# Alternating a pair's two graphs along the rows of a split convolution's operands

## The chip, the cores and the metric

The kernel runs on one core of a Trainium2 chip. The metric is device time in microseconds, from the program's start to its end, as the median of several runs. TensorE multiplies matrices, VectorE and ScalarE work elementwise, GpSimd does elementwise work too, and SyncE issues the loads and stores.

## The reference, cut to what matters

There are 32 graphs of 256 nodes with 128 features. Each goes through two layers with a residual: a graph convolution with a normalised adjacency, and then a unit with a convolution along the nodes, a distance-weighted message sum and GRU gates. The change touches only the convolution along the nodes (17 taps, 128 x 128 each) and the sum behind it:

```python
xc = jnp.transpose(x, (0, 2, 1))
h = _bn(_conv1d(xc, conv1_w, 0), bn1_g, bn1_b, bn1_m, bn1_v)
h = jax.nn.relu(h)
h = _bn(_conv1d(h, conv2_w, 8), bn2_g, bn2_b, bn2_m, bn2_v)
x_conv = jnp.transpose(jax.nn.relu(h + xc), (0, 2, 1))
...
gi = x_in @ w_ih.T + b_ih
gh = x @ w_hh.T + b_hh
```

x here is the normalised input of the layer, and x_in is x_conv beside the message sum.

## The kernel before

The graphs go in 16 pairs, and a step h works on several pairs at once: the first layer of pair h + 1, the first convolution (`first_conv`), distances and messages of pair h, and the gates of pair h - 2. The order on each engine is written out by hand in a function `step` per engine; `sweep` runs it for h = 2 to 16, four steps to a turn of the loop. q is the parity of the step. Engines wait for one another by semaphores.

Values that TensorE multiplies in the format fp32r are split into a high and a low part, so each product takes three matmuls (hi x hi, lo x hi, hi x lo, L333 to L335).

The 17-tap convolution is not computed tap by tap. The nodes of a graph are taken by four phases (node 4j + f), and the product is built from sums and differences of phases. `own_conv` (60 matmuls, L414) and `shared_conv` (63 matmuls, L442) each work on two pairs, that is four graphs, at a time: own_conv in odd steps (q = 1), shared_conv in the even step that follows. One matmul takes 64 positions of each of four graphs, 256 columns. Its moving operand starts at tap t within the row of each graph:

```python
c1_hi = sb("c1_hi", [P, 4, 4, ROW], F32R)    # phase, graph, position
last = pe.matmul(ps_own[p][:, z * N:(z + 1) * N].rearrange("p (g j) -> p g j", g=4),
                 w(...), c1_parts[part == 2][:, p + 2 * z, :, t:t + QPH], ...)
```

Here QPH is 64 and ROW is 68. The operands are made so: ScalarE writes the high part of the first convolution's result (`c1_hi`, L705) and the whole of it (`c1`, L708); GpSimd makes the low part (`split_c1`, L1317) and adds phases in `add_pairs` (L1306, L1308, L1311), five sums for each pair; ScalarE and GpSimd split these (`sums_hi`, L692, and `sums_lo`, L1325).

VectorE puts the results together: `add_h` (L1071, two instructions per two pairs, in odd steps) adds the layer's input hT, taken by phases, to own_conv's result; `add_own_t` (L1080) and `add_shared` (L1088) add the other parts in even steps; `join` (L1097, one instruction per pair) adds the two and puts the nodes back in order, in `cr`. ScalarE and VectorE split cr (L697, L1055) for the gates.

In an odd step VectorE's order is: finish the output of pair h - 3 (L1044), message bias (L1064), `residual0` (L901, which waits for TensorE's project, L365), statistics (L869 to L884), the mask (L1051), statistics of the next input (L875 to L884), join, add_h, `split_h` (L915, the low part of the next pair's hT), and then the split of cr. On TensorE project stands behind the first 14 matmuls of own_conv. The gate product ps_z behind the messages (L477) waits for hT_lo of split_h; its bank is the one that split_h reads. In an even step join stands behind add_shared, and there is no add_h.

Of the kernel before, what the change touches and what calls it, by code (L numbers as in the profile page):

```python
# [26 lines left out]
P = 128  # L27
# [24 lines left out]
def build_program(nc, x, adj, w0_in, w1_in, w2_in, wms_in, wih_in, whh_in, cols_in, rows_in, bse_in, y):  # L52
# [21 lines left out]
    QPH = N // 4  # L74
# [9 lines left out]
    with ExitStack() as ctx:  # L84
# [85 lines left out]
        sums_hi = sb("sums_hi", [P, 5, 4, ROW], F32R)  # L170
        sums_lo = sb("sums_lo", [P, 5, 4, ROW], F32R)
# [154 lines left out]
        def _(pe):  # L326
# [68 lines left out]
            def own_conv(h, a, b):  # L395

                k = 0
                for part in range(3):
                    for p in range(2):
                        for z in range(2):  # L400
                            for t in range(A0):
                                if a <= k < b:
# [21 lines left out]
            def shared_conv(h, a, b):  # L424

                k = 0
                for out, at, signal, taps_of in ((ps_own_t[:, 0:N], OWN_T, 0, AT), (ps_own_t[:, N:COLS], OWN_T + AT * P, 1, AT),
                                                 (ps_sum_t, SUM_T, 4, AT),
                                                 (ps_sum[:, 0:N], SUM, 2, S0), (ps_sum[:, N:COLS], SUM + S0 * P, 3, S1)):
                    for part in range(3):  # L430
                        for t in range(taps_of):
                            if a <= k < b:
# [7 lines left out]
                                if k == OWN_TS:  # L440
                                    pe.wait_ge(own_added, h)
                                last = pe.matmul(out.rearrange("p (g j) -> p g j", g=4),  # L442
                                                 w(w_lo if part == 1 else w_hi, at + t * P),
                                                 sums_parts[part == 2][:, signal, :, t:t + QPH],
# [203 lines left out]
        def _(act):  # L648
# [41 lines left out]
            def split_sums(n, q):  # L690
                act.wait_ge(sums_ready, n + 1)
                act.activation(sums_hi[:, :, 2 * q:2 * q + 2, 1:SROW], sums[:, :, :, 0:SROW - 1],  # L692
                               ACT.Copy).then_inc(sums_hi_ready, 1)
# [6 lines left out]
            def c1_parts(n, q, exact):  # L700
# [164 lines left out]
        def _(dve):  # L865
# [90 lines left out]
            for part in (c1_hi, c1_lo):  # L956
                for at in (0, 2 + QPH):
                    dve.memset(part[:, :, :, at:at + 2].bitcast(F32), 0.0).then_inc(consts_ready, 1)
# [3 lines left out]
            for part in (sums_hi, sums_lo):  # L962
                for at, pad in ((0, 1), (SROW, ROW - SROW)):
                    dve.memset(part[:, :, :, at:at + pad].bitcast(F32), 0.0).then_inc(consts_ready, 1)
# [127 lines left out]
            def join(h, n, q):  # L1092
# [148 lines left out]
        def _(pool):  # L1241
# [59 lines left out]
            def add_pairs(n, q):  # L1301
# [3 lines left out]
                first, rows_of = (C1ROW, 2), (4, SROW)  # L1305
                pool.tensor_tensor(sums[:, 0:2], nodes(q, 2, (1, 2), first, rows_of), nodes(q, 4, (1, 2), first, rows_of),  # L1306
                                   ALU.add).then_inc(pair_sums_ready, 1)
                pool.tensor_tensor(sums[:, 2:4], nodes(q, 1, (2, 2), first, rows_of), nodes(q, 2, (2, 2), first, rows_of),  # L1308
                                   ALU.add).then_inc(pair_sums_ready, 1)
                pool.wait_ge(pair_sums_ready, 2 * (n + 1))  # L1310
                pool.tensor_tensor(sums[:, 4, :, 0:SROW - 1], sums[:, 2, :, 1:SROW], sums[:, 3, :, 0:SROW - 1],  # L1311
                                   ALU.add).then_inc(sums_ready, 1)

            def split_c1(n, q):

                pool.wait_ge(c1_ready, n + 1)
                pool.tensor_tensor(c1_lo[:, :, 2 * q:2 * q + 2, 2:2 + QPH],  # L1317
                                   c1[q][:, :, C1PAD:C1PAD + N].rearrange("p b (j f) -> p f b j", f=4),
                                   c1_hi[:, :, 2 * q:2 * q + 2, 2:2 + QPH].bitcast(F32),
# [84 lines left out]
```

## Time and profile before

| what | us |
|---|---|
| median of 3 runs | 410.57 (409.25 to 411.88) |
| the profiled execution | 409.95 |
| its span, first to last instruction | 408.1 |
| TensorE matmul busy | 373.5 (92%) |
| VectorE busy | 302.9 (74%) |
| ScalarE busy | 252.9 (62%) |
| GpSimd busy | 167.0 (41%) |
| TensorE's share of the chain that ended last | 79% |
| mean granted TensorE clock | 0.966 of full speed |

The span is what the trace covers; 1.85 us of the execution's time lie around it. The chain is followed back from the last instruction: at each step to what released it, or to the instruction before it on its engine. Matmuls are pipelined: the duration of one (0.29 us for 256 columns) is longer than the time from its start to the next one's start, and several in a row are priced by the latter. The same holds for VectorE's instructions in a row.

### The profile page before, as it was taken

To read this page: it belongs to the slowest core of one execution; us is meant where nothing else is said; L and a number is where in the kernel's file an instruction comes from. 1 tells how busy PE (TensorE), PEld (TensorE's weight loads), DVE (VectorE), ACT (ScalarE), POOL (GpSimd) and SP (SyncE) were. 2 spreads that over 40 slices of the span, in tenths; PEclk is the share of its full clock that TensorE was granted. 3 is DMA by queue.
4 is the path that set the end of the run, shared out by engine and by line. 5 is a ranking of instruction groups with operands and counts; after the bars stand their busy time and mean duration, and the time that the engine had idled before them with its cause. 6 is when DMAs were issued, how large, how long until landed. Compare 5 with 4: busy or idle time off the path is not lost.

```text
span 408.1 us, 7123 instructions
## 1 busy us (share of the span) xinstructions
PE 373.5 (92%) x2376; PEld 338.9 (83%) x2376; DVE 302.9 (74%) x796; ACT 252.9 (62%) x565; POOL 167.0 (41%) x187
## 2 busy tenths in 40 slices
PE   5676934999999999999999999999999999999993
PEld 5465923999989898989899998989898989988972
DVE  4389769677978687858787697858785888566665
ACT  2537565485858767676758585776767675663242
POOL 2713654643716182534534471617253453231000
PEclk9697995999999999999999999999999999999997
DMA  6630202001203030303021020303030000000001
GB/s 196 222 94 1 77 0 79 1 2 31 74 2 104 0 105 2 104 2 100 4 73 29 22 81 0 103 0 103 0 105 0 27 0 27 1 28 0 27 0 51
DMA packets 26938, 19.15 MB, mean 47 GB/s; under 512 B 1440, under 2 KB 26656, under 8 KB 26784
## 3 DMA queue, kind: packets, MB, share of 16 engines
q1 hardware_dynamic: 26096, 18.55, 15.0%
q10 hardware_dynamic: 816, 0.27, 0.3%
q8 instruction: 14, 0.23, 0.2%
q14 instruction: 12, 0.10, 0.1%
HBM read 14.62 MB, written 4.19 MB: 46 GB/s over the span
## 4 chain that ended last, share of the span: by engine, by line
PE 79%; DVE 9%; POOL 5%; issue 2%; ACT 2%; DMA 2%; ACTq 0%; DVEq 0%; POOLq 0%
PE psum L442 15%; PE psum L414 13%; PE psum L333 8%; PE psum L334 8%; PE psum L335 8%; PE psum L477 7%; PE psum L356 6%; PE psum L365 3%; PE psum L389 3%; PE psum L346 3%; PE psum L467 2%; DMA bse<-in_bse 2%; PE psum L377 2%; POOL roots L1246 1%; PE psum L371 1%
## 5 line engine op out<-in xcount | busy, mean ns | idle before, releaser
L1317 POOL TENSOR_TENSOR c_lo<-c,c_hi 128x512 fp32r<-128x512 f32 x16 | 24.9, 1557 | 100.9 <-DVE k_node L948 100.9
L1060 DVE TENSOR_TENSOR nmp_lo<-psum,nmp_hi 128x512 fp32r<-128x512 f32 x16 | 11.1, 692 | 41.2 <-ACT nmp_hi L742 41.2
L1246 POOL TENSOR_TENSOR roots<-powers,minus_half 128x8 f32<-128x8 f32 x16 | 30.8, 1924 | 23.0 <-ACT adjT L661 14.0
L1325 POOL TENSOR_TENSOR sums_lo<-sums,sums_hi 128x650 fp32r<-128x650 f32 x16 | 25.4, 1586 | 34.1 <-ACT sums_hi L692 34.1
L718 ACT ACTIVATE kL<-psum 32x256 fp32r<-32x256 f32 x32 | 12.0, 376 | 42.8 <-PE psum L457 42.4
L667 ACT ACTIVATE h<-X,shift,scale 128x128 f32<-128x128 f32 x64 | 26.3, 483 | 14.8 <-POOL shift L1250 14.8
L356 PE MATMUL psum<-adjT,h 128*128 128x256 f32 x128 | 32.1, 396 | 3.3 <-ACT h L667 3.3
L333 PE MATMUL psum<-hT_hi,w_hi 128*128 128x512 f32 x64 | 29.7, 464 | 4.2 <-DVE hT_lo L915 4.2
L477 PE MATMUL psum<-kern,msg 128*128 128x256 f32 x128 | 30.9, 385 | 1.7 <-DVE kern L1051 1.7
L442 PE MATMUL psum<-sums_hi,w_hi 128*128 128x256 f32 x168 | 29.9, 296 | 0.0
L442 PE MATMUL psum<-sums_hi,w_lo 128*128 128x256 f32 x168 | 29.8, 288 | 0.0
L356 PEld LDWEIGHTS psum<-adjT,h 128*128 128x128 f32 x128 | 24.3, 199 | 6.4 <-issue 3.5
L1259 POOL TENSOR_TENSOR rstd<-power,minus_half 128x4 f32<-128x4 f32 x16 | 16.3, 1017 | 32.1 <-DVE power L884 32.1
L477 PEld LDWEIGHTS psum<-kern,msg 128*128 128x128 f32 x128 | 24.5, 193 | 5.9 <-issue 2.2
L414 PE MATMUL psum<-c_hi,w_hi 128*128 128x256 f32 x160 | 27.3, 316 | 1.7 <-issue 0.9
L442 PE MATMUL psum<-sums_lo,w_hi 128*128 128x256 f32 x168 | 27.5, 288 | 0.0
L335 PE MATMUL psum<-hT_lo,w_hi 128*128 128x512 f32 x64 | 25.7, 402 | 0.0
L334 PE MATMUL psum<-hT_hi,w_lo 128*128 128x512 f32 x64 | 25.7, 402 | 0.0
L414 PEld LDWEIGHTS psum<-c_hi,w_hi 128*128 128x128 f32 x160 | 23.1, 206 | 2.9 <-issue 1.6
L661 ACT ACTIVATE adjT<-psum 128x256 f32<-128x256 f32 x64 | 23.3, 371 | 3.2 <-PE psum L346 3.2
L1051 DVE TENSOR_TENSOR kern<-kern,adjT 128x512 f32<-128x512 f32 x32 | 22.9, 755 | 2.6 <-ACT kern L728 2.6
L742 ACT ACTIVATE nmp_hi<-psum 128x512 fp32r<-128x512 f32 x16 | 9.5, 596 | 24.4 <-PE psum L335 22.3
(159 smaller groups left out, 1110.8 us busy)
## 6 DMA issues: line engine op xcount, KB each, us to landing
ADJ<-in_adj SPq DMA_DIRECT2D x32, 256.0 KB, 3.0
X<-in_x SPq DMA_DIRECT2D x15, 256.0 KB, 3.7
out_y<-stretch_a SPq DMA_DIRECT2D x15, 256.0 KB, 2.3
stretch_a<-in_w SPq DMA_DIRECT2D x1, 1088.0 KB, 7.4
w_f<-in_wih SPq DMA_DIRECT2D x1, 384.0 KB, 4.8
X<-in_x ACTq DMA_DIRECT2D x1, 256.0 KB, 3.6
out_y<-stretch_a SPq DMA_DIRECT2D x2, 128.0 KB, 1.8
w_f<-in_whh SPq DMA_DIRECT2D x1, 192.0 KB, 4.2
```

The lines of the kernel that those rows point to most:

```text
L333: pe.matmul(out, lh, rh, start=first, stop=False)
L334: pe.matmul(out, ll, rh, start=False, stop=False)
L335: return pe.matmul(out, lh, rl, start=False, stop=last)
L356: last = pe.matmul(out[:, b * N:(b + 1) * N], h0[:, b * NT + mt, :], adjT[d][:, b, mt, :], start=mt == 0, stop=mt == NT - 1)
L414: last = pe.matmul(ps_own[p][:, z * N:(z + 1) * N].rearrange("p (g j) -> p g j", g=4), w(w_lo if part == 1 else w_hi, OWN + ((z * 2 + p) * ...
L442: last = pe.matmul(out.rearrange("p (g j) -> p g j", g=4), w(w_lo if part == 1 else w_hi, at + t * P), sums_parts[part == 2][:, signal, :, ...
L477: last = pe.matmul(ps_nmp[:, b * N:(b + 1) * N], msg[:, b * NT + mt, :], edges[:, b, mt, :], start=mt == 0, stop=mt == NT - 1)
L661: act.activation(adjT[d][:, b, mt, :], banks[b][:, mt * N:(mt + 1) * N], ACT.Copy, accum_out=powers0[:, 1, t:t + 1]).then_inc(adjT_copied, 1)
L667: last = act.activation(h0[:, t, :], X[q][:, t, :], ACT.Relu, scale=scale0[:, t:t + 1], bias=shift0[:, t:t + 1])
L1246: pool.tensor_tensor(roots0[q][:], powers0[:], minus_half[:], ALU.pow).then_inc(roots0_ready, 1)
L1317: pool.tensor_tensor(c1_lo[:, :, 2 * q:2 * q + 2, 2:2 + QPH], c1[q][:, :, C1PAD:C1PAD + N].rearrange("p b (j f) -> p f b j", f=4), c1_hi[: ...
L1325: pool.tensor_tensor(sums_lo[:, :, 2 * q:2 * q + 2, 1:SROW], sums[:, :, :, 0:SROW - 1], sums_hi[:, :, 2 * q:2 * q + 2, 1:SROW].bitcast(F32 ...
```

## The change

The two graphs of a pair now alternate along the rows of c1_hi, c1_lo, sums, sums_hi and sums_lo: the row holds (position, graph) with the graph innermost. A matmul's moving operand becomes two pieces (one for each pair) of 128 contiguous elements, and its result in PSUM has the two graphs alternating too. ScalarE and GpSimd write the operands in the new order with as many instructions as before. VectorE takes the graphs apart again: add_h reads hT with the two graphs alternating and is cut into four instructions per call (two pairs, two halves of the phases), and join is cut into one instruction per graph.

```diff
-        c1_hi = sb("c1_hi", [P, 4, 4, ROW], F32R)
-        c1_lo = sb("c1_lo", [P, 4, 4, ROW], F32R)
-        sums = sb("sums", [P, 5, 2, SROW])
+        c1_hi = sb("c1_hi", [P, 4, 2, ROW, 2], F32R)
+        c1_lo = sb("c1_lo", [P, 4, 2, ROW, 2], F32R)
+        sums = sb("sums", [P, 5, SROW, 2])
...
-                                        ps_own[p][:, z * N:(z + 1) * N].rearrange("p (g j) -> p g j", g=4),
+                                        ps_own[p][:, z * N:(z + 1) * N].rearrange("p (q j b) -> p q j b", q=2, b=2),
...
-                                        c1_parts[part == 2][:, p + 2 * z, :, t:t + QPH],
+                                        c1_parts[part == 2][:, p + 2 * z, :, t:t + QPH, :],
...
-                                                 sums_parts[part == 2][:, signal, :, t:t + QPH],
+                                                 sums_parts[part == 2][:, signal, :, t:t + QPH, :],
...
-                    act.activation(c1_hi[:, :, 2 * q:2 * q + 2, 2:2 + QPH], ps_c1.rearrange("p (b j f) -> p f b j", b=2, f=4),
+                    act.activation(c1_hi[:, :, q, 2:2 + QPH, :], ps_c1.rearrange("p (b j f) -> p f j b", b=2, f=4),
...
             def add_h(h, d, p):
 
                 dve.wait_ge(own_done, h + p)
-                dve.scalar_tensor_tensor(out=own[:, p], in0=ps_own[p].rearrange("p (r c) -> p r c", r=2), scalar=bn_scale[:, 1:2],
-                                         in1=hT[:, d - 1:d + 1].rearrange("p q (c r f) -> p f r (q c)", r=2, f=2)[:, p],
-                                         op0=ALU.mult, op1=ALU.add).then_inc(own_added, 1)
+                for k in range(2):
+                    at_h = hT[:, d - 1 + k].rearrange("p (b j r f) -> p f r j b", b=2, r=2, f=2)
+                    for r in range(2):
+                        c = slice(k * 2 * QPH, (k + 1) * 2 * QPH)
+                        last = dve.scalar_tensor_tensor(out=own[:, p, r, c].rearrange("p (j b) -> p j b", b=2),
+                                                        in0=ps_own[p][:, r * N:(r + 1) * N][:, c].rearrange("p (j b) -> p j b", b=2),
+                                                        scalar=bn_scale[:, 1:2], in1=at_h[:, p, r],
+                                                        op0=ALU.mult, op1=ALU.add)
+                last.then_inc(own_added, 1)
...
-                c = slice(q * 2 * QPH, (q + 1) * 2 * QPH)
-                dve.tensor_tensor(cr.rearrange("p (c r f) -> p r f c", r=2, f=2),
-                                  shared[:, :, c].unsqueeze(2).broadcast_to([P, 2, 2, 2 * QPH]),
-                                  own[:, :, :, c].rearrange("p f r c -> p r f c"), ALU.add).then_inc(cr_ready, 1)
+                for b in range(2):
+                    c = slice(q * 2 * QPH + b, (q + 1) * 2 * QPH, 2)
+                    last = dve.tensor_tensor(cr[:, b * N:(b + 1) * N].rearrange("p (j r f) -> p r f j", r=2, f=2),
+                                             shared[:, :, c].unsqueeze(2).broadcast_to([P, 2, 2, QPH]),
+                                             own[:, :, :, c].rearrange("p f r j -> p r f j"), ALU.add)
+                last.then_inc(cr_ready, 1)
...
-                pool.tensor_tensor(sums[:, 0:2], nodes(q, 2, (1, 2), first, rows_of), nodes(q, 4, (1, 2), first, rows_of),
+                pool.tensor_tensor(sums[:, 0:2], nodes(q, 2, (1, 2), rows_of, graphs), nodes(q, 4, (1, 2), rows_of, graphs),
...
-                                   c1[q][:, :, C1PAD:C1PAD + N].rearrange("p b (j f) -> p f b j", f=4),
+                                   c1[q][:, :, C1PAD:C1PAD + N].rearrange("p b (j f) -> p f j b", f=4),
```

On VectorE, in an odd step (h = 3), from the statistics of the next input (L884, after the change L885) to the split of cr (L1055, then L1056). stretch_b holds own, shared and cr. Before:

```order
L884 TENSOR_TENSOR powers<-parts 128x4 [waits stats0_ready]
L1097 TENSOR_TENSOR stretch_b<-stretch_b 128x4x128 [waits own_t_added,shared_ready]
L1071 SCALAR_TENSOR_TENSOR stretch_b<-psum,bn_scale,hT 128x512 [waits own_done,cr_ready]
L1071 SCALAR_TENSOR_TENSOR stretch_b<-psum,bn_scale,hT 128x512 [waits own_done]
L915 SCALAR_TENSOR_TENSOR hT_lo<-psum,hT_hi 128x512 [waits hT_ready]
L1055 SCALAR_TENSOR_TENSOR xc_lo<-stretch_b,xc_hi 128x512 [waits xc_hi_ready]
```

After:

```order
L885 TENSOR_TENSOR powers<-parts 128x4 [waits stats0_ready]
L1105 TENSOR_TENSOR stretch_b<-stretch_b 128x4x64 [waits own_t_added,shared_ready]
L1105 TENSOR_TENSOR stretch_b<-stretch_b 128x4x64
L1076 SCALAR_TENSOR_TENSOR stretch_b<-psum,bn_scale,hT 128x128 [waits own_done,cr_ready]
L1076 SCALAR_TENSOR_TENSOR stretch_b<-psum,bn_scale,hT 128x128 x3
L1076 SCALAR_TENSOR_TENSOR stretch_b<-psum,bn_scale,hT 128x128 [waits own_done]
L1076 SCALAR_TENSOR_TENSOR stretch_b<-psum,bn_scale,hT 128x128 x3
L916 SCALAR_TENSOR_TENSOR hT_lo<-psum,hT_hi 128x512 [waits hT_ready]
L1056 SCALAR_TENSOR_TENSOR xc_lo<-stretch_b,xc_hi 128x512 [waits xc_hi_ready]
```

join is now two instructions and add_h eight instead of two; the order of the work, what waits and for what are the same, and the write of hT_lo stands behind ten instructions instead of three. TensorE's, ScalarE's and GpSimd's instructions keep their number and order.

## Rows read from the trace of the kernel before

**Rows 1.** Busy time by engine in one pair of steps: stretch, length, engines (instructions), clock, DMA.

```profile
201.30:245.60 44.30, 44.30 (x293) 40.84 (x292) 34.88 (x94) 31.29 (x72) 20.29 (x22) 1.00 0.16 47
```

**Rows 2.** Chain of waits, an even and an odd step: start us, us, what.

```profile
211.67 1.95 PE psum L442 x16
...
216.98 2.08 PE psum L442 x17
...
219.50 0.24 PE psum L333
...
222.28 1.73 PE psum L477 x8
...
234.02 1.94 PE psum L414 x16
...
236.50 1.95 PE psum L414 x16
```

**Rows 3.** Groups by line and form: shapes, count, busy us, mean ns, idle before.

```profile
L1071 DVE SCALAR_TENSOR_TENSOR stretch_b<-psum,bn_scale,hT 128x512 f32<-128x512 f32 x16 | 17.4, 1126 | 0.2
...
L901 DVE SCALAR_TENSOR_TENSOR RES<-psum,roots,xb 128x128 f32<-128x128 f32 x44 | 12.4, 345 | 10.8 <-PE psum L365 8.9 <-issue 1.9
...
L1080 DVE SCALAR_TENSOR_TENSOR stretch_b<-psum,bn_scale,stretch_b 128x512 f32<-128x512 f32 x16 | 11.3, 745 | 0.3 <-issue 0.3
```

**Rows 4.** VectorE's timeline in an odd step: start us, us, instruction.

```profile
233.84 1.12 DVE L901 SCALAR_TENSOR_TENSOR RES<-psum,roots,xb 128x128 f32<-128x128 f32 x4 [0.47 <-PE psum L365]
...
235.91 0.17 DVE L875 TENSOR_TENSOR parts<-stats 128x8 f32<-128x8 f32 x1
...
239.96 1.33 DVE L878 TENSOR_SCALAR mean<-parts 128x4 f32<-128x4 f32 x1
...
241.56 1.08 DVE L1097 TENSOR_TENSOR stretch_b<-stretch_b 128x512 f32<-128x512 f32 x1
242.68 2.17 DVE L1071 SCALAR_TENSOR_TENSOR stretch_b<-psum,bn_scale,hT 128x512 f32<-128x512 f32 x2
244.76 0.70 DVE L915 SCALAR_TENSOR_TENSOR hT_lo<-psum,hT_hi 128x512 fp32r<-128x512 f32 x1
```

**Rows 5.** Timeline: hT_lo and the weight load behind it, odd, odd, even step.

```profile
200.51 0.69 DVE L915 SCALAR_TENSOR_TENSOR hT_lo<-psum,hT_hi 128x512 fp32r<-128x512 f32 x1
...
201.25 0.19 PEld L333 LDWEIGHTS psum<-hT_hi,w_hi 128*128 128x128 f32 x1
...
245.58 0.19 PEld L333 LDWEIGHTS psum<-hT_hi,w_hi 128*128 128x128 f32 x1
...
221.44 0.69 DVE L915 SCALAR_TENSOR_TENSOR hT_lo<-psum,hT_hi 128x512 fp32r<-128x512 f32 x1 [0.41 <-ACT hT L829]
...
223.63 0.19 PEld L333 LDWEIGHTS psum<-hT_hi,w_hi 128*128 128x128 f32 x1
```

**Rows 6.** Timeline of GpSimd and, for comparison, of VectorE, odd and even steps.

```profile
231.73 1.56 POOL L1317 TENSOR_TENSOR c_lo<-c,c_hi 128x512 fp32r<-128x512 f32 x1 [6.08 <-DVE k_node L948]
...
234.95 0.47 POOL L1311 TENSOR_TENSOR sums<-sums 128x130 f32<-128x130 f32 x1
...
239.78 1.49 POOL L1325 TENSOR_TENSOR sums_lo<-sums,sums_hi 128x650 fp32r<-128x650 f32 x1
...
241.80 2.22 POOL L1246 TENSOR_TENSOR roots<-powers,minus_half 128x8 f32<-128x8 f32 x1 [0.53 <-DVE powers L884]
...
214.27 1.41 DVE L1080 SCALAR_TENSOR_TENSOR stretch_b<-psum,bn_scale,stretch_b 128x512 f32<-128x512 f32 x2
...
218.98 1.65 POOL L1246 TENSOR_TENSOR roots<-powers,minus_half 128x8 f32<-128x8 f32 x1 [2.02 <-ACT adjT L661]
...
219.95 1.08 DVE L1097 TENSOR_TENSOR stretch_b<-stretch_b 128x512 f32<-128x512 f32 x1
```

**Rows 7.** Timeline at start-up: add_h of h = 1, and TensorE's wait behind it.

```profile
65.13 2.13 DVE L1071 SCALAR_TENSOR_TENSOR stretch_b<-psum,bn_scale,hT 128x512 f32<-128x512 f32 x2
...
71.61 0.77 PE L477 MATMUL psum<-kern,msg 128*128 128x256 f32 x1 [0.22 <-DVE kern L1051]
```

More of the change, by code:

```diff
@@ L166, in build_program @@
         c1 = [sb(f"c1_{q}", [P, 2, C1ROW]) for q in range(2)]
-        c1_hi = sb("c1_hi", [P, 4, 4, ROW], F32R)
-        c1_lo = sb("c1_lo", [P, 4, 4, ROW], F32R)
-        sums = sb("sums", [P, 5, 2, SROW])
-        sums_hi = sb("sums_hi", [P, 5, 4, ROW], F32R)
-        sums_lo = sb("sums_lo", [P, 5, 4, ROW], F32R)
+        c1_hi = sb("c1_hi", [P, 4, 2, ROW, 2], F32R)
+        c1_lo = sb("c1_lo", [P, 4, 2, ROW, 2], F32R)
+        sums = sb("sums", [P, 5, SROW, 2])
+        sums_hi = sb("sums_hi", [P, 5, 2, ROW, 2], F32R)
+        sums_lo = sb("sums_lo", [P, 5, 2, ROW, 2], F32R)
         shared_t = part_of(stretch_b, 0)[:, 0:N]
@@ L441, in shared_conv @@
                                     pe.wait_ge(own_added, h)
-                                last = pe.matmul(out.rearrange("p (g j) -> p g j", g=4),
+                                last = pe.matmul(out.rearrange("p (q j b) -> p q j b", q=2, b=2),
                                                  w(w_lo if part == 1 else w_hi, at + t * P),
-                                                 sums_parts[part == 2][:, signal, :, t:t + QPH],
+                                                 sums_parts[part == 2][:, signal, :, t:t + QPH, :],
                                                  start=part == 0 and t == 0, stop=part == 2 and t == taps_of - 1)
@@ L691, in split_sums @@
                 act.wait_ge(sums_ready, n + 1)
-                act.activation(sums_hi[:, :, 2 * q:2 * q + 2, 1:SROW], sums[:, :, :, 0:SROW - 1],
+                act.activation(sums_hi[:, :, q, 1:SROW, :], sums[:, :, 0:SROW - 1, :],
                                ACT.Copy).then_inc(sums_hi_ready, 1)
@@ L957, in _ @@
                 for at in (0, 2 + QPH):
-                    dve.memset(part[:, :, :, at:at + 2].bitcast(F32), 0.0).then_inc(consts_ready, 1)
+                    dve.memset(part[:, :, :, at:at + 2, :].bitcast(F32), 0.0).then_inc(consts_ready, 1)
             for part in c1:
@@ L963, in _ @@
                 for at, pad in ((0, 1), (SROW, ROW - SROW)):
-                    dve.memset(part[:, :, :, at:at + pad].bitcast(F32), 0.0).then_inc(consts_ready, 1)
+                    dve.memset(part[:, :, :, at:at + pad, :].bitcast(F32), 0.0).then_inc(consts_ready, 1)
             for at in (0, TAPS + 1):
@@ L1304, in add_pairs @@
                     pool.wait_ge(sums_lo_ready, n)
-                first, rows_of = (C1ROW, 2), (4, SROW)
-                pool.tensor_tensor(sums[:, 0:2], nodes(q, 2, (1, 2), first, rows_of), nodes(q, 4, (1, 2), first, rows_of),
+                graphs, rows_of = (C1ROW, 2), (4, SROW)
+                pool.tensor_tensor(sums[:, 0:2], nodes(q, 2, (1, 2), rows_of, graphs), nodes(q, 4, (1, 2), rows_of, graphs),
                                    ALU.add).then_inc(pair_sums_ready, 1)
-                pool.tensor_tensor(sums[:, 2:4], nodes(q, 1, (2, 2), first, rows_of), nodes(q, 2, (2, 2), first, rows_of),
+                pool.tensor_tensor(sums[:, 2:4], nodes(q, 1, (2, 2), rows_of, graphs), nodes(q, 2, (2, 2), rows_of, graphs),
                                    ALU.add).then_inc(pair_sums_ready, 1)
                 pool.wait_ge(pair_sums_ready, 2 * (n + 1))
-                pool.tensor_tensor(sums[:, 4, :, 0:SROW - 1], sums[:, 2, :, 1:SROW], sums[:, 3, :, 0:SROW - 1],
+                pool.tensor_tensor(sums[:, 4, 0:SROW - 1, :], sums[:, 2, 1:SROW, :], sums[:, 3, 0:SROW - 1, :],
                                    ALU.add).then_inc(sums_ready, 1)
@@ L1316, in split_c1 @@
                 pool.wait_ge(c1_ready, n + 1)
-                pool.tensor_tensor(c1_lo[:, :, 2 * q:2 * q + 2, 2:2 + QPH],
-                                   c1[q][:, :, C1PAD:C1PAD + N].rearrange("p b (j f) -> p f b j", f=4),
-                                   c1_hi[:, :, 2 * q:2 * q + 2, 2:2 + QPH].bitcast(F32),
+                pool.tensor_tensor(c1_lo[:, :, q, 2:2 + QPH, :],
+                                   c1[q][:, :, C1PAD:C1PAD + N].rearrange("p b (j f) -> p f j b", f=4),
+                                   c1_hi[:, :, q, 2:2 + QPH, :].bitcast(F32),
                                    ALU.subtract).then_inc(c1_lo_ready, 1)
@@ L1324, in split_sums @@
                 pool.wait_ge(sums_hi_ready, n + 1)
-                pool.tensor_tensor(sums_lo[:, :, 2 * q:2 * q + 2, 1:SROW], sums[:, :, :, 0:SROW - 1],
-                                   sums_hi[:, :, 2 * q:2 * q + 2, 1:SROW].bitcast(F32),
+                pool.tensor_tensor(sums_lo[:, :, q, 1:SROW, :], sums[:, :, 0:SROW - 1, :],
+                                   sums_hi[:, :, q, 1:SROW, :].bitcast(F32),
                                    ALU.subtract).then_inc(sums_lo_ready, 1)
```

## The prediction

> **What bounds the kernel now.** I first read the busy time of one pair of steps, then the chain of waits, and then the timeline of each engine around the lines that the diff touches. In the middle of the run TensorE is busy without a gap: 44.30 of 44.30 us in one pair of steps (an even and an odd one), while VectorE is busy 34.88 and GpSimd 20.29 [rows 1]. The chain of waits there is TensorE from end to end. So a microsecond saved on TensorE counts, unless another engine, now just in time, becomes late.
>
> One is just in time. In an odd step VectorE has an unbroken run of work from L901, which TensorE's project releases (233.84), to L915, which writes hT_lo [rows 4]. TensorE's next use of hT_lo, the weight load of L333 for ps_z, waits for it. In one odd step hT_lo ends at 200.51 + 0.69 = 201.20 and the load starts at 201.25; in the next it ends at 244.76 + 0.70 = 245.46 and the load starts at 245.58 [rows 4, 5]. The margin is 0.05 to 0.12 us; I take 0.08. In an even step hT_lo ends at 221.44 + 0.69 = 222.13 for a load at 223.63, a margin of 1.5 us [rows 5]. There are six odd steps of this kind (h = 3, 5, ..., 13; h = 15 has no split_h). Both functions that the diff cuts into more instructions, join and add_h, stand in this run of work ahead of hT_lo.
>
> **The change on TensorE.** The count and size of the convolutions' matmuls stay: 480 of own_conv (L414) and 504 of shared_conv (L442), 256 columns each. What changes is the moving operand: four pieces of 64 elements that begin at element t become two pieces of 128 that begin at element 2t. What one costs now: L442 takes 1.95 / 16 = 0.1219 and 2.08 / 17 = 0.1224 us, so 122.1 ns; L414 takes 1.94 / 16 and 1.95 / 16, so 121.6 ns [rows 2]. What pieces can cost at most is read from operands in one piece. The twelve matmuls L333 to L335 of 512 contiguous columns from 219.50 to 222.28 take 2.78 / 12 = 0.2317 us [rows 2], or 115.8 ns for 256 columns. So the pieces cost 6.3 ns in L442 and 5.8 in L414. No row has two pieces of 128. Bounds: nothing goes, or the whole 6.3 and 5.8 go. With half as many pieces I take half: 3.2 and 2.9 ns. A farther row would give more: L477 streams 256 plain fp32 columns in 1.73 / 8 = 0.216 us [rows 2]; if that is two passes, one takes 108 ns, 14 below L442.
>
> Sum on TensorE: eight even steps (h = 2 to 16) of 63 matmuls, 8 x 63 x 3.2 = 1.61 us. Of an odd step's 60 matmuls, 14 stand ahead of project and bring VectorE's run forward: 6 x 14 x 2.9 = 0.24. The other 46 (0.13 us) only make TensorE arrive earlier at the load that waits, so they are lost if hT_lo is late. The own_conv of h = 1 and of h = 15 bring 60 x 2.9 = 0.17 each. Together 2.2 us.
>
> **The change on VectorE.** add_h was two instructions of 512 elements and becomes eight of 128. Two L1071 take 2.17 us, one 1.126, so from start to start 1.04 [rows 3, 4]. To price the pieces I split an instruction into a fixed part and a part per element. Contiguous ones of the same kind (out of PSUM, with a scalar operand): four L901 of 128 take 1.12 us, one 0.345, so (1.12 - 0.345) / 3 = 0.258 from start to start [rows 3, 4]; two L1080 of 512 take 1.41, one 0.745, so 0.665 [rows 3, 6]. That is (0.665 - 0.258) / 384 = 1.06 ns per element and 0.122 us fixed. L1071 reads hT at every fourth element, and its (1.04 - 0.122) / 512 = 1.79 ns per element is what this costs. The new in1 alternates between the two graphs, 1 KB apart, and advances 16 bytes per pair. That order is in no row. Bounds: 1.06 (as contiguous, 8 x 0.258 = 2.06, nothing added) and 2.52 (the surcharge doubled, 8 x 0.445 = 3.56, 1.48 added). I take 1.79, since still no element stands beside the one before: 8 x (0.122 + 0.229) = 2.81 against 2.08, so +0.73 us.
>
> join becomes two instructions of 256, with the same writes at every fourth element and reads now at every second. One more fixed part: +0.12 us.
>
> By the Trainium skill ("SBUF — State Buffer", section "SBUF: two separate sides"), SBUF is read in lines of 16 bytes, and full bandwidth needs two accesses to a line. L1071's 1.79 against 1.06 ns agrees. By that rule add_h's new in1 costs 1.79 still, as taken, and join's new reads, two to a line, cost nothing more. Counted in such lines, one third of the matmuls' surcharge would stay instead of half; TensorE would gain about 2.9 us instead of 2.2 and the time would be 412.4.
>
> **What lies behind what.** In an odd step hT_lo comes 0.73 + 0.12 = 0.85 us later after project. The margin hides 0.08, so TensorE stands for 0.77 us more, 6 x 0.77 = 4.6 us. Behind the waiting load TensorE holds the rest of the gates and the next step's first_conv. VectorE idles for TensorE further on, so nothing is made up. In even steps the 0.12 of join lies inside the 1.5 us. At start-up the two L1071 of add_h(1) take 65.13 to 67.26, in VectorE's run up to the mask for which TensorE's L477 at 71.61 waits [rows 7]: +0.73.
>
> ScalarE and GpSimd keep their instruction counts. The strided operand of c1_hi's split, of split_c1 and of add_pairs still has no two neighbours in a row; I cost these at nothing. On GpSimd the four instructions from 231.73 to 234.95 + 0.47 = 235.42 have cover up to 235.91, when VectorE's next instruction with two SBUF inputs (L875) starts [rows 4, 6]: 0.49 us. Without it VectorE's run is held: L878 (239.96, 1.33 us for 4 elements) ends at 241.29 just behind GpSimd's L1325 (239.78 + 1.49 = 241.27) [rows 4, 6].
>
> Sum: 4.6 + 0.73 - 2.2 = +3.1 us. The profiled execution took 409.95 (a span of 408.1 and 1.85 around it), 0.6 below the median of 410.57. 409.95 + 3.1 = **413.1 us**.
>
> **The rivals.**
> - *VectorE's pieces cost no more than contiguous ones* (this ends on the other side). At 1.06 ns per element add_h adds nothing, and a step loses only 0.12 - 0.08 = 0.04 us. The time is 409.95 + 0.24 - 2.2 = 408.0. Break-even lies at 6 x (x + 0.12 - 0.08) + x = 2.2, so where add_h grows by x = 0.28 us, or 1.33 ns per element. For it: the two reads of a pair come from places far apart, which may overlap. Against: L1071.
> - *The matmuls gain the whole surcharge or more.* With 6.3 and 5.8 ns they gain 4.4 us, so 410.9. With 108 ns each, 9.9 us, so 405.4. For it: L477. Against: even contiguous fp32r operands take 115.8.
> - *The matmuls gain nothing*, the change not doing what it says: 409.95 + 4.6 + 0.73 = 415.3. For it: 0.4 to 0.5 ns per column is already near the contiguous rate.
> - *GpSimd's inputs, now in runs of two, become slower* and hold VectorE's L875. It decides from 0.49 us per odd step on. At one and a half times the price the four instructions (3.69 us) grow by 1.8, 1.3 beyond the cover. Half of this gives 413.1 + 6 x 0.65 = 417.0. Against: no two elements were neighbours before either.
> - *GpSimd slips in between join's two halves.* Its L1246 starts at 241.80, while join runs [rows 4, 6]; if it took hold after the first half, the second would wait for the rest of its 1.65 us, at most some 1.5: 413.1 + 6 x 1.5 = 422. Against: in an even step L1097 starts at 219.95, while L1246 runs from 218.98 for 1.65, and takes its usual 1.08 [rows 6]. The Trainium skill ("SBUF — State Buffer", section "Who interferes with whom") says that the first of the two engines holds the shared port for its whole instruction when a VectorE instruction has two SBUF inputs. By that rule L1097 should have waited at 219.95; the trace does not agree for L1246, though for L1325 and L878 it does.
>
> **How the numbers follow.** Chances: the forecast (412 to 414.6) 0.42; cheap pieces on VectorE 0.20; a larger gain on TensorE 0.11; no gain 0.10; slower GpSimd 0.12; GpSimd between the halves 0.05. One per cent is about what a measurement of this kernel tells from no change, so the limits are 406.5 and 414.7. Faster takes the upper half of the larger gain and the cases in which cheap pieces and a larger gain meet: 0.14. Slower takes no gain, both GpSimd cases and the edge of the forecast: 0.31. The rest, 0.55, is no change. The range from 406.5 to 418 leaves out the largest gain below and GpSimd between the halves above.
>
> **What would show it.** Right: L442 and L414 near 119 ns from start to start; eight instructions of add_h in about 2.8 us, 0.35 apart; the weight load of L333 after the messages of odd steps standing some 0.6 to 0.9 us behind the last load of L477, and right behind hT_lo; even steps shorter by 0.2 us. Wrong: add_h's pieces 0.26 apart (cheap pieces), matmuls at 122 (no gain) or below 116 (more gain), L875 of an odd step held by GpSimd's sums (slower GpSimd), or a second half of join over 1 us long (the port).

## The result, and the profile after

The changed kernel takes 415.3 us (median of 10 runs, 412.5 to 417.4) against 410.25 for the kernel before in the same comparison: a ratio of 1.011 (95% interval 1.0074 to 1.0147). A second comparison gave 415.1 us and 1.0134 (1.0099 to 1.017). So it is 1.1 to 1.3% slower, where 413.1 us, in a range of 406.5 to 418, was forecast. The profiled execution took 412.58 us, close to the forecast, but it is one of the kernel's quickest. What lies between is a finding below.

The page's first and fourth parts (busy time, and the chain of waits by engine and line):

```profile
span 410.5 us, 7187 instructions
PE 375.7 (92%) x2376; PEld 338.3 (82%) x2376; DVE 309.4 (75%) x860; ACT 253.7 (62%) x565; POOL 168.9 (41%) x187
PE 62%; DVE 25%; issue 5%; POOL 4%; ACT 2%; DMA 1%; ACTq 0%; DVEq 0%; POOLq 0%
```

The chain's share that runs through TensorE fell from 79% to 62%. VectorE now has 25%. Where it enters is seen in one pair of steps, by busy time (columns as in [rows 1]) and then by the chain of waits:

```profile
202.65:247.38 44.73, 44.47 (x291) 40.62 (x291) 35.52 (x102) 31.22 (x71) 20.28 (x22) 1.00 0.16 47
```

```profile
199.01 2.98 DVE stretch_b L1076 x8
201.99 0.61 DVE hT_lo L916
202.65 0.50 PE psum L334
...
212.92 1.93 PE psum L443 x16
...
215.40 1.93 PE psum L443 x16
...
218.19 2.05 PE psum L443 x17
```

Before, TensorE was busy 44.30 of 44.30 us. Now it is busy 44.47 of 44.73; since the ends of matmuls are modelled, this shows only part of the wait, which the weight loads below show whole. The chain leaves TensorE at the weight load of L334 and goes through hT_lo into the eight pieces of add_h. L443 takes 1.93 / 16 = 120.6 ns from start to start, against 122.1 [rows 2]. VectorE in that odd step, by the timeline:

```profile
235.03 1.12 DVE L902 SCALAR_TENSOR_TENSOR RES<-psum,roots,xb 128x128 f32<-128x128 f32 x4 [0.47 <-PE psum L366]
237.09 0.17 DVE L876 TENSOR_TENSOR parts<-stats 128x8 f32<-128x8 f32 x1
...
241.14 1.21 DVE L879 TENSOR_SCALAR mean<-parts 128x4 f32<-128x4 f32 x1
...
242.61 1.09 DVE L1105 TENSOR_TENSOR stretch_b<-stretch_b 128x256 f32<-128x256 f32 x2
243.74 2.99 DVE L1076 SCALAR_TENSOR_TENSOR stretch_b<-psum,bn_scale,hT 128x128 f32<-128x128 f32 x8
246.64 0.68 DVE L916 SCALAR_TENSOR_TENSOR hT_lo<-psum,hT_hi 128x512 fp32r<-128x512 f32 x1
```

The run from L902 to hT_lo takes 246.64 - 235.03 = 11.61 us, against 10.92 [rows 4]. add_h takes 246.64 - 243.74 = 2.90 (0.363 per piece), against 2.08. join takes 1.13, as before (1.12), though it is two instructions now. L879 takes 1.21, against 1.33. TensorE's weight loads (the timeline of the loads) show the wait:

```profile
202.65 0.19 PEld L334 LDWEIGHTS psum<-hT_hi,w_hi 128*128 128x128 f32 x1 [0.66 <-DVE hT_lo L916]
...
224.82 0.19 PEld L334 LDWEIGHTS psum<-hT_hi,w_hi 128*128 128x128 f32 x1
...
247.38 0.19 PEld L334 LDWEIGHTS psum<-hT_hi,w_hi 128*128 128x128 f32 x1 [0.66 <-DVE hT_lo L916]
```

In all six odd steps this load starts 0.05 us behind the end of hT_lo, and 0.85 to 0.95 us behind the last load of L478, which it follows at 0.22 in even steps. From load to load an odd step takes 247.38 - 224.82 = 22.56 us (before: 245.58 - 223.63 = 21.95) and an even step 224.82 - 202.65 = 22.17 (before: 223.63 - 201.25 = 22.38 [rows 5]). So a pair takes 0.4 us more. The first load of this kind (h = 2) comes at 90.72 us before and at 90.51 now. From it to the end of the span the traces take 317.39 and 319.98 us: 2.6 us more.

GpSimd in the same odd step (the rows that answer to L1317, L1311, L1325 and L1246 of before), and its two larger additions by line and form:

```profile
232.92 1.57 POOL L1326 TENSOR_TENSOR c_lo<-c,c_hi 128x512 fp32r<-128x512 f32 x1 [6.22 <-DVE k_node L949]
...
236.58 0.42 POOL L1320 TENSOR_TENSOR sums<-sums 128x130 f32<-128x130 f32 x1
...
240.96 1.36 POOL L1334 TENSOR_TENSOR sums_lo<-sums,sums_hi 128x650 fp32r<-128x650 f32 x1
242.85 1.76 POOL L1255 TENSOR_TENSOR roots<-powers,minus_half 128x8 f32<-128x8 f32 x1 [0.54 <-DVE powers L885]
```

```profile
L1315 POOL TENSOR_TENSOR sums<-c 128x264 f32<-128x264 f32 x16 | 18.5, 1158 | 0.0
...
L1317 POOL TENSOR_TENSOR sums<-c 128x264 f32<-128x264 f32 x16 | 15.0, 939 | 0.0
```

The four instructions ahead of VectorE's L876 took 3.69 us before [rows 6]. From L1326's start at 232.92 to 236.58 + 0.42 = 237.00 they now take 4.08. L876 starts at 237.09, so 0.09 us of the cover of 0.49 is left, and nothing is held. L1334 is shorter (1.36 against 1.49 [rows 6]). It ends at 242.32, and L879, which ended just behind it before too, at 242.35.

### The profile page after: what moved, and what is told of

Read it like the earlier page. It is cut to its first block, busy times and chain, and to the rows that moved or that the text cites. A ratio compares the mean times of both kernels' runs of the same rounds, so it can differ in the third digit from the quotient of the medians.

```text
span 410.5 us, 7187 instructions
## 1 busy us (share of the span) xinstructions
PE 375.7 (92%) x2376; PEld 338.3 (82%) x2376; DVE 309.4 (75%) x860; ACT 253.7 (62%) x565; POOL 168.9 (41%) x187
## 4 chain that ended last, share of the span: by engine, by line
PE 62%; DVE 25%; issue 5%; POOL 4%; ACT 2%; DMA 1%; ACTq 0%; DVEq 0%; POOLq 0%
PE psum L443 15%; PE psum L334 7%; PE psum L336 7%; PE psum L335 7%; PE psum L357 6%; DVE stretch_b L1076 5%; PE psum L478 5%; PE psum L415 4%; DVE stats L870 3%; PE psum L366 3%; PE psum L390 3%; DVE RES L902 2%; DVE parts L876 2%; DVE kern L1052 2%; PE psum L378 2%
## 5 line engine op out<-in xcount | busy, mean ns | idle before, releaser
L1326 POOL TENSOR_TENSOR c_lo<-c,c_hi 128x512 fp32r<-128x512 f32 x16 | 25.2, 1576 | 108.6 <-DVE k_node L949 108.6
L1334 POOL TENSOR_TENSOR sums_lo<-sums,sums_hi 128x650 fp32r<-128x650 f32 x16 | 24.3, 1519 | 34.3 <-ACT sums_hi L693 34.3
L1255 POOL TENSOR_TENSOR roots<-powers,minus_half 128x8 f32<-128x8 f32 x16 | 28.2, 1765 | 23.0 <-ACT adjT L662 12.9
L334 PE MATMUL psum<-hT_hi,w_hi 128*128 128x512 f32 x64 | 29.2, 457 | 5.9 <-DVE hT_lo L916 5.9
L478 PE MATMUL psum<-kern,msg 128*128 128x256 f32 x128 | 31.7, 392 | 2.6 <-DVE kern L1052 2.6
L478 PEld LDWEIGHTS psum<-kern,msg 128*128 128x128 f32 x128 | 24.8, 195 | 6.9 <-issue 3.0
L443 PE MATMUL psum<-sums_hi,w_hi 128*128 128x256 f32 x168 | 29.6, 293 | 0.0
L443 PE MATMUL psum<-sums_hi,w_lo 128*128 128x256 f32 x168 | 29.5, 286 | 0.0
L415 PE MATMUL psum<-c_hi,w_hi 128*128 128x256 f32 x160 | 26.9, 312 | 1.7 <-issue 0.9
L443 PE MATMUL psum<-sums_lo,w_hi 128*128 128x256 f32 x168 | 27.3, 286 | 0.0
L415 PEld LDWEIGHTS psum<-c_hi,w_hi 128*128 128x128 f32 x160 | 22.7, 204 | 2.9 <-issue 1.6
```

What stands on the lines that cost most here:

```text
L334: pe.matmul(out, lh, rh, start=first, stop=False)
L443: last = pe.matmul(out.rearrange("p (q j b) -> p q j b", q=2, b=2), w(w_lo if part == 1 else w_hi, at + t * P), sums_parts[part == 2][:, s ...
L478: last = pe.matmul(ps_nmp[:, b * N:(b + 1) * N], msg[:, b * NT + mt, :], edges[:, b, mt, :], start=mt == 0, stop=mt == NT - 1)
L1255: pool.tensor_tensor(roots0[q][:], powers0[:], minus_half[:], ALU.pow).then_inc(roots0_ready, 1)
L1326: pool.tensor_tensor(c1_lo[:, :, q, 2:2 + QPH, :], c1[q][:, :, C1PAD:C1PAD + N].rearrange("p b (j f) -> p f j b", f=4), c1_hi[:, :, q, 2:2 ...
L1334: pool.tensor_tensor(sums_lo[:, :, q, 1:SROW, :], sums[:, :, 0:SROW - 1, :], sums_hi[:, :, q, 1:SROW, :].bitcast(F32), ALU.subtract).then_ ...
```

## The experiments

**The changed kernel again**, with no edit.

> The changed kernel once more, unaltered. Its profiled execution took 412.58 us (before: 409.95), but the median of its runs is 415.3 (before: 410.25), so 2.4 us more apart than the two traces are. If the trace taken so far is typical of the kernel, the new one shows the same steps: about 0.43 us more per pair of steps, and the median comes nearer to 413. If it is one of the kernel's quick executions, the new median stays near 415, and a trace of such an execution should show where the other 2 to 3 us lie (start-up, or more waiting per odd step).

Measured: 415.12 us, ratio 1.0134. Its profiled execution took 413.86 us. The steps are nearly those of the first trace (odd ones 22.56 to 22.64, even ones 22.12 to 22.16 us), and the load of h = 2 comes at 91.94 us instead of 90.51, so the difference lies at start-up. There L478, the messages behind the mask of h = 1, took 3.75 us for eight matmuls, where it took 1.96 in the first trace. The chain of waits of the first trace and of this one:

```profile
72.08 1.96 PE psum L478 x8
```

```profile
71.58 3.75 PE psum L478 x8
```

The granted clock explains it. Busy time in the first 2 us of these matmuls, in the first trace and in this one (the third number from the end is the clock):

```profile
72.00:74.00 2.00, 1.93 (x9) 1.75 (x10) 1.20 (x1) 0.00 (x0) 2.00 (x1) 1.00 0.00 0
```

```profile
72.00:74.00 2.00, 2.00 (x6) 1.55 (x6) 0.71 (x1) 0.00 (x0) 1.91 (x1) 0.50 0.00 0
```

At 0.50 TensorE runs at the lower level (1.2 GHz), at 1.00 at the upper (2.4 GHz). In both executions it had stood still for several microseconds behind hT_lo and the distances.

**The pieces alone**: the kernel before, add_h and join cut as in the change, the old layout kept.

```diff
-                dve.scalar_tensor_tensor(out=own[:, p], in0=ps_own[p].rearrange("p (r c) -> p r c", r=2), scalar=bn_scale[:, 1:2],
-                                         in1=hT[:, d - 1:d + 1].rearrange("p q (c r f) -> p f r (q c)", r=2, f=2)[:, p],
-                                         op0=ALU.mult, op1=ALU.add).then_inc(own_added, 1)
+                for k in range(2):
+                    at_h = hT[:, d - 1 + k].rearrange("p (c r f) -> p f r c", r=2, f=2)
+                    for r in range(2):
+                        c = slice(k * 2 * QPH, (k + 1) * 2 * QPH)
+                        last = dve.scalar_tensor_tensor(out=own[:, p, r, c], in0=ps_own[p][:, r * N:(r + 1) * N][:, c],
+                                                        scalar=bn_scale[:, 1:2], in1=at_h[:, p, r],
+                                                        op0=ALU.mult, op1=ALU.add)
+                last.then_inc(own_added, 1)
```

(and join in two, one graph each.)

> The kernel before with VectorE's pieces alone: add_h in eight instructions of 128 and join in two of 256, the layout and the matmuls as before. Theory (the pieces make hT_lo late in six odd steps): a piece about 0.35 us, eight about 2.8 to 2.9 against 2.08, the weight load behind the messages of an odd step 0.7 to 0.75 us later against the one before it, 6 x 0.72 = 4.3 us, and 0.8 at start-up: +5.1, ratio about 1.012. No gain in even steps. Rival (the layout is what costs, through GpSimd's slower sums or TensorE): within 0.3% of before. Rival (the alternation of the graphs in hT makes the pieces dear): a piece of 128 here takes clearly under 0.35 us, near 0.26, and the time stays within 1 us of before.

Measured: 414.05 us, ratio 1.0112 (1.007 to 1.0154). VectorE's timeline of an odd step, and the weight load behind it:

```profile
243.84 1.07 DVE L1103 TENSOR_TENSOR stretch_b<-stretch_b 128x256 f32<-128x256 f32 x2
244.95 2.90 DVE L1075 SCALAR_TENSOR_TENSOR stretch_b<-psum,bn_scale,hT 128x128 f32<-128x128 f32 x8
247.76 0.70 DVE L915 SCALAR_TENSOR_TENSOR hT_lo<-psum,hT_hi 128x512 fp32r<-128x512 f32 x1
```

```profile
248.50 0.19 PEld L333 LDWEIGHTS psum<-hT_hi,w_hi 128*128 128x128 f32 x1 [0.70 <-DVE hT_lo L915]
```

Eight pieces take 247.76 - 244.95 = 2.81 us, 0.351 each, as the theory had it. Odd steps take 22.60 to 22.67 us, even ones 22.22 to 22.25. So even steps lose 0.1 us without any gain of the matmuls: from a load that had to wait to the second matmul behind it 0.34 us pass, where 0.45 passed before, so a little of the wait is made up. The pieces by themselves make the kernel about as slow as the whole change does, and the rivals that blame the layout or the alternation in hT fall.

**The layout alone**: the changed kernel with add_h and join of the kernel before. All the work is there, but the result has its nodes and graphs in another order.

> The changed kernel with add_h and join as they were before (two instructions of 512, one of 512); the result then has its nodes and graphs in another order, all the work is there. Theory: the matmuls keep what they gained (0.12 us per even step in the trace, 8 x 0.12 = 1.0 us, and 6 x 14 x 1.5 ns = 0.1 ahead of project, 0.2 in the convolutions that nothing follows), and hT_lo is no later than before: -1.3 us, ratio about 0.997. The four instructions of GpSimd ahead of L876 take 0.37 us more than before, with a cover of 0.49, so they hold nothing. Rival (GpSimd's sums hold VectorE): L876 of an odd step stands behind L1320, and the time is at or above that of before. Rival (the gain of the matmuls is only a lower start of the gates): no difference at all, 1.000.

Measured: 408.8 us, ratio 0.997 (0.9949 to 0.9991). VectorE's timeline and the weight load of an odd step:

```profile
239.75 1.20 DVE L879 TENSOR_SCALAR mean<-parts 128x4 f32<-128x4 f32 x1
...
242.35 2.17 DVE L1072 SCALAR_TENSOR_TENSOR stretch_b<-psum,bn_scale,hT 128x512 f32<-128x512 f32 x2
244.44 0.68 DVE L916 SCALAR_TENSOR_TENSOR hT_lo<-psum,hT_hi 128x512 fp32r<-128x512 f32 x1
```

```profile
245.35 0.19 PEld L334 LDWEIGHTS psum<-hT_hi,w_hi 128*128 128x128 f32 x1
```

The load waits for nothing: hT_lo ends at 244.44 + 0.68 = 245.12, 0.23 us ahead of it. Odd steps take 21.93 us, even ones 22.26 to 22.30, together 0.1 less than before. From the load of h = 2 to the end the trace takes 316.45 us, 0.9 less than before's 317.39. So the layout does save TensorE time; the medians put 1.2 us (0.3%) on it, the trace somewhat less. GpSimd's slower sums hold nothing.

**add_h of odd steps moved** behind split_h and split_xc, in the changed kernel.

```diff
                 if q == 1 and exists(n):
                     join(h - 1, n, 1)
-                if q == 1 and exists(h):
-                    if exists(n):
-                        dve.wait_ge(cr_ready, n + 1)
-                    add_h(h, d, 0)
-                    add_h(h, d, 1)
...
                 if exists(n):
                     split_xc(n)
+                if q == 1 and exists(h):
+                    if exists(n):
+                        dve.wait_ge(cr_ready, n + 1)
+                    add_h(h, d, 0)
+                    add_h(h, d, 1)
                 if exists(h):
                     split_nmp(h, q)
```

> The changed kernel with add_h of odd steps moved behind split_h and split_xc on VectorE, into the 1.8 us in which VectorE waits for ScalarE's nmp_hi. Nothing else is altered; add_h of start-up stays. Theory: hT_lo no longer stands behind add_h, TensorE never waits for it in odd steps (the weight load follows the last load of L478 at its own pace), so the 0.6 us per odd step goes and what the matmuls gained stays: before + 0.8 (start-up) - 1.3 = about 409.5, ratio to before 0.999, and 3 to 5 us under the changed kernel. Rival (add_h in its new place makes split_nmp, rg and the gates behind them late): a new wait of 0.5 to 1 us per odd step, and the time stays at 413 to 416. Rival (the loss is not in the wait for hT_lo): no change against the changed kernel.

Measured: 411.37 us, ratio 1.0032 (1.0007 to 1.0057). VectorE's timeline in an odd step:

```profile
245.34 0.69 DVE L916 SCALAR_TENSOR_TENSOR hT_lo<-psum,hT_hi 128x512 fp32r<-128x512 f32 x1 [0.85 <-ACT hT L830]
245.95 0.68 DVE L1056 SCALAR_TENSOR_TENSOR xc_lo<-stretch_b,xc_hi 128x512 fp32r<-128x512 f32 x1
246.55 2.98 DVE L1076 SCALAR_TENSOR_TENSOR stretch_b<-psum,bn_scale,hT 128x128 f32<-128x128 f32 x8
250.03 0.69 DVE L1061 TENSOR_TENSOR nmp_lo<-psum,nmp_hi 128x512 fp32r<-128x512 f32 x1 [0.51 <-ACT nmp_hi L743]
```

hT_lo no longer stands behind add_h, and the 2.9 us of add_h fit in front of nmp_hi with 0.51 us to spare. Steps take 21.92 and 22.26 us, as expected, and the wait is gone. The total was expected at 409.5 and is 1.9 us more. Since the steps are right, the rest is at start-up, where add_h(1) still stands ahead of the mask: L478 took 3.67 us for the eight matmuls behind that mask here. The next runs test that.

**add_h moved at start-up too**, in the changed kernel (after_both), in the kernel before (before_both), and at start-up alone in the changed kernel (after_start).

```diff
-            add_h(1, 1, 0)
-            add_h(1, 1, 1)
             split_rest()
             mask(1, 1)
             split_gates()
+            add_h(1, 1, 0)
+            add_h(1, 1, 1)
```

> The changed kernel with add_h moved in both places: in odd steps behind split_h and split_xc (as in the run after_moved), and at start-up behind the mask and the weights' split. Theory: the steps go as in after_moved (21.92 and 22.26 us from load to load of L334, 0.13 less per pair than before's 21.95 and 22.36), and at start-up the mask comes 2.9 us earlier on VectorE, of which TensorE can use at most the 1.04 us that L478 waited: together 0.5 to 1.5 us under after_moved's 411.4, so about 410.3, ratio to before 0.998 to 1.001. Rival (TensorE's clock at start-up, not VectorE's work, sets when the first even step begins): no change against after_moved.

Measured: 408.48 us, ratio 0.9969 (0.9945 to 0.9994). Its median is the lowest of all, under both kernels, and 2.9 us under after_moved's (2.6 by the ratios, as the two were measured in different comparisons). The rival falls, and the gain at start-up is larger than the 1.04 us that was expected at most.

> The kernel before with the same two moves of add_h and nothing else. Theory: before's odd steps lose nothing to hT_lo (its margin of 0.05 to 0.13 us is not negative), so the moves bring nothing there, and at start-up L477 waited 0.22 us for the mask: ratio 0.998 to 1.000, steps of 21.95 and 22.36 as before. Then what after_both is better by is the matmuls' gain alone. Rival (add_h's place costs before something too): over 0.5% faster than before.

Measured: 408.72 us, ratio 0.998 (0.9959 to 1.000); odd steps of 21.93, even ones of 22.35 us. In the steps the new layout is worth 44.28 - 44.20 = 0.08 us per pair (after_both: 21.92 and 22.28). The medians of the two kernels differ by 0.24 us, which these runs don't tell apart.

> The changed kernel with only the add_h of start-up moved behind the mask and the weights' split; odd steps as in the changed kernel. Theory: 0.5 to 1.5 us under the changed kernel (start-up), 413.8 to 414.8 where that is at 415.2, ratio to before about 1.010; the odd steps still wait 0.6 us. Rival (what lies between the profiled execution of the changed kernel and its median comes from the clock at start-up, and add_h's length there decides it): 2 us or more under the changed kernel.

Measured: 413.25 us, ratio 1.0084 (1.0055 to 1.0114), 1.9 us under the changed kernel's median (1.1 to 2.1 by the ratios): between theory and rival, which these runs don't separate. Odd steps still wait (22.62 us).

Together: after_start and after_both move all eight pieces (2.9 us) from ahead of the mask, and the medians fall by 1.9 and 2.9 us. What the longer add_h alone costs there is read from layout_only and after_moved, of one comparison: their steps are alike (44.20 and 44.18 us per pair), as is the time from the load of h = 2 to the end (316.45 and 316.24), and add_h(1) is two instructions in the first and eight pieces in the second. The medians are 408.8 and 411.37, so the 0.8 us of growth costs about 2.6. Their traces show 2.2 us of it (that load comes at 90.81 and 93.04). From the first messages (54.91 and 55.13) to those behind the mask 16.93 and 17.75 us pass, which is the growth itself. From there to the load it is 18.97 and 20.16: 1.2 us more. In both traces no matmul runs between 60 and 62 us, and the granted clock falls to the lower level at about 62.6; it comes back at 72.83 in layout_only and at 76.33 in after_moved. The chain of waits of layout_only, after_moved and after_both:

```profile
71.84 2.46 PE psum L478 x8
```

```profile
72.88 3.67 PE psum L478 x8
```

```profile
68.77 1.90 PE psum L478 x8
```

Over the traces, the eight matmuls of L478 (or L477) behind the mask take 1.90 to 2.60 us in all five kernels where add_h(1) is two instructions or stands behind the mask, and 3.62 to 3.75 in five of the seven executions where it is eight pieces ahead of the mask; in the other two 1.96 and 1.97.

That the later mask makes the low clock last longer is argued from this pattern, not shown by itself.

**One piece of 256 per matmul** (one_piece). The edit at L443, L415 alike:

```diff
-                                                 sums_parts[part == 2][:, signal, :, t:t + QPH, :],
+                                                 sums_parts[part == 2][:, signal].rearrange("p q j b -> p (q j b)")[:, 2 * t:2 * t + N],
```

> The changed kernel with the moving operand of L415 and L443 read as one piece of 256 contiguous elements from 2t on, in place of two pieces of 128; the convolution then takes the wrong elements for the second pair, all matmuls are there. Theory (the number of pieces carries the surcharge over a contiguous operand, half of which should have gone with half of the pieces): 16 matmuls in a row take 16 x 115.8 ns = 1.85 us, against 1.93 in the changed kernel and 1.95 before. Rival (where the operand begins carries it): 1.92 to 1.93, no change. The time barely moves either way, since odd steps still wait for hT_lo: at most 8 x 63 x 4 ns = 2 us less.

Measured, by the chain of waits in an even step:

```profile
213.01 1.89 PE psum L443 x16
...
215.49 1.90 PE psum L443 x16
...
218.26 2.03 PE psum L443 x17
```

1.89 to 1.90 us for 16 lies between theory and rival, so neither holds: the operand in one piece still takes over 118 ns.

**The same piece, and the two pieces, begun at element 0** for every tap (piece_at_0 and pieces_at_0):

```diff
-                                                 sums_parts[part == 2][:, signal, :, t:t + QPH, :],
+                                                 sums_parts[part == 2][:, signal].rearrange("p q j b -> p (q j b)")[:, 0:N],
```

```diff
-                                                 sums_parts[part == 2][:, signal, :, t:t + QPH, :],
+                                                 sums_parts[part == 2][:, signal, :, 0:QPH, :],
```

> As one_piece, but the one piece of 256 begins at element 0 for every tap (the convolution takes wrong elements; all matmuls are there). one_piece took 1.89 us for 16 matmuls, 118.4 ns each, where half of a contiguous matmul of 512 columns is 115.8. Theory (a matmul has a fixed price, so that half of one of 512 columns is not the price of one of 256, and the true surcharge of four pieces was only 122 - 118.4): again 1.89 us. Rival (where the operand begins costs the other 2.6 ns): 1.85 us.

> The changed kernel with its two pieces of 128, but every tap reads from element 0 of the row (wrong elements, all matmuls are there). Theory (only the number of pieces and a fixed price count): 16 matmuls in 1.92 to 1.93 us, as in the changed kernel. Rival (the beginning counts): 2.6 ns less each, 1.88 us.

Measured, by the same view, piece_at_0 first:

```profile
216.20 1.88 PE psum L443 x16
...
218.67 1.91 PE psum L443 x16
...
221.46 2.00 PE psum L443 x17
```

```profile
214.94 1.89 PE psum L443 x16
...
217.42 1.90 PE psum L443 x16
...
220.20 2.02 PE psum L443 x17
```

These 49 matmuls take 5.82 us in one_piece, 5.79 in piece_at_0 and 5.81 in pieces_at_0. Before they took 1.95 + 1.96 + 2.08 = 5.99, and in the changed kernel 1.93 + 1.93 + 2.05 = 5.91. Per matmul that is 122.2 ns before, 120.6 changed, 118.8 with one piece, 118.2 with one piece at 0 and 118.6 with two pieces at 0; the rounding of the rows allows 0.3 ns, so the last three are not told apart. piece_at_0 shows why 115.8 was out of reach: a contiguous matmul of 256 columns takes about 118.2 ns, more than half of one of 512. pieces_at_0 goes to its rival: two pieces that begin at element 0 cost no more than one. So the surcharge of two pieces needs both, the second piece and a beginning away from element 0.

The start times of the single matmuls in the traces say which beginnings. Mean time from start to start between neighbours of L442 (L443) in an unbroken row, over the last seven even steps, by the tap t:

| ns | t = 0 | 1 | 2 | 3 | 4 |
|---|---|---|---|---|---|
| before (four pieces from t) | 117.9 | 120.4 | 127.0 | 123.4 | 117.0 |
| changed (two pieces from 2t) | 118.4 | 121.6 | 119.5 | 121.7 | 118.9 |
| one_piece (one from 2t) | 119.2 | 118.1 | 117.8 | 117.9 | 120.2 |

Pieces that begin at a multiple of four elements (t = 0 and 4 before, every even t after) take 117.0 to 119.5 ns, near one piece at 0 (117.4 to 119.4). The surcharge lies in the other taps: three of the first four before, every second one after.

The timed runs of these three, one each, took 412.16, 415.28 and 414.05 us, near or within the 412.5 to 417.8 of the changed kernel's own; their odd steps wait as its do.

## Why the prediction was right or wrong

- **What bounds the kernel, and that hT_lo becomes late:** right. The load waits in all six odd steps, 0.05 us behind hT_lo, and VectorE's pieces are the cause (cut_only, after_moved). The margin was read too large: a load that waits for hT_lo starts 0.05 us behind it, so of the 0.05 and 0.12 us nothing was free in the one odd step and 0.07 in the other.
- **The matmuls:** somewhat under half of the surcharge goes, near to what was taken, but the surcharge itself was set too high. The step that failed is the price of a contiguous operand, read as half of a matmul of 512 columns (115.8 ns). Measured about 118.2, so the surcharge of L442 was 122.2 - 118.2 = 4.0 ns and 1.6 of it went, not 3.2 of 6.3. The whole layout brought about 1.2 us by the medians and 0.9 in the trace (layout_only), where 2.2 were forecast. By the lines of 16 bytes (the Trainium skill, "SBUF — State Buffer", section "SBUF: two separate sides") one third should have stayed. 2.4 of 4.0 ns stay, so the trace does not agree on how much; it agrees on where, as pieces that begin at a multiple of four elements, 16 bytes, show next to no surcharge. The rival of no gain came out at 415.3 us, the measured median, by chance: the matmuls do gain.
- **add_h:** right but a little small. 0.351 us was forecast; in the old reading order a piece takes exactly that (cut_only), in the alternating order 0.363. Eight cost 0.82 us more, not 0.73.
- **join:** +0.12 was forecast for one more fixed part; nothing is seen (1.13 against 1.12).
- **hT_lo:** 0.85 us later was forecast. 0.69 was measured from L902's start: +0.82 for add_h, +0.01 for join, -0.12 for L879, which was not foreseen. Odd steps take 0.6 us more, not 0.7, and even steps 0.2 less, as forecast, but half of that is the wait made up behind the load (cut_only).
- **The steps as a sum:** from the load of h = 2 to the end 2.6 us more were measured, and the terms of the forecast that belong there give 4.6 - 0.24 - 7 x 0.2 - 0.17 = 2.8. That they agree is luck in part. The layout gains 0.6 to 0.9 there (316.60 in after_both against 317.20 in before_both; layout_only), so the waits cost about 3.2 to 3.5. The wait was set too dear by 1.1 to 1.4 us and the gain too large by 0.9 to 1.2, and the two errors nearly cancel.
- **Start-up:** this term was mis-sized: VectorE's own lateness is not all that counts there. +0.73 was forecast, from add_h's own growth; layout_only and after_moved put 2.6 us there (2.2 in their traces), of which 1.2 stand behind the mask, in messages and what follows at the lower clock.
- **One trace for the median:** the forecast took one profiled execution for the median, and this failed too. That the first trace, 412.58 us, came near the 413.1 is luck: its start-up was no longer than before's (90.51 against 90.72), as its first messages began 1.2 us earlier (53.78 against 54.94) and the clock was back for those behind the mask. Five traces have the changed kernel's order throughout (after, after_again, one_piece, pieces_at_0, piece_at_0). They reach the load of h = 2 at 90.51, 91.94, 90.75, 92.80 and 94.05 us, and from there all five take 319.1 to 320.0. So the 3 us between the quickest and the slowest of these executions (412.16 and 415.28) lie ahead of that load. Part of it (up to 2.4 us: the first messages begin at 53.78 to 56.19) lies ahead of add_h(1) too, where these five kernels are nearly alike. How the 2.5 us between the first trace and the median divide between the two parts stays open.
- **ScalarE and GpSimd at nothing:** the time is right, the cost is not. add_pairs became dearer (L1315 1158 ns, before 893), and 0.40 of the 0.49 us of cover was used. The rival of slower GpSimd missed by 0.09 us.
- **GpSimd between join's halves:** did not happen. L1255 starts at 242.85, within join's 1.13 us, and join takes no longer for it.

## What to carry to other kernels

Before cutting an instruction into pieces, look at which wait ends just behind it, and whether the work can stand behind the instruction that is waited for: here the same 2.9 us cost 0.6 us per odd step in one place and nothing two instructions further on. Price a small matmul from rows of its own size, not as a fraction of a larger one, and look at where its pieces begin before counting them: here pieces that began at a multiple of four fp32 elements cost almost nothing. Compare start-up over several executions before trusting one trace for a difference of 2 us.

## What the runs showed of the hardware that was not expected

- A contiguous fp32r matmul of 256 columns takes about 118.2 ns from start to start, one of 512 231.7: the price per column is not the whole. Two pieces cost more than one only where they do not begin at a multiple of four elements (121.6 ns at t = 1 and 3, 118.4 to 119.5 at the even t). Four pieces take 120.4, 127.0 and 123.4 ns where they begin one, two and three elements past such a place.
- GpSimd's additions of 264 elements with a run of two as innermost dimension took 1158 and 939 ns, where rows of 66 took 893 and 782. Its subtraction of 650 elements became shorter in odd steps (1.36 us against 1.49).
- The eight matmuls of messages behind the mask at start-up took 1.96 or 3.75 us in two executions of the same kernel, at a granted clock of 1.00 or 0.50. Work of 0.8 us on VectorE ahead of that mask moved the median by 2.6 us.
